# A gated cross-attention and expert block: batch 1's second first-chunk before y(2), loads and statistics in another order, one wait left out

**Trace summary.** One profiled execution on the slowest core, in us unless ns is written; L12 is line 12 of the kernel. 1 busy time (PEld: TensorE's weight loads), 2 busy tenths in 40 slices (PEclk: granted clock), 3 DMA queues, 4 the chain that ended last, 5 costly groups with the idle time before them and its releaser, 6 DMA issues.

```text
span 371.6 us, 6246 instructions
## 1 busy us (share of the span) xinstructions
PE 362.3 (97%) x2146; PEld 341.8 (92%) x2146; DVE 244.6 (66%) x722; ACT 170.0 (46%) x283; POOL 179.8 (48%) x114
## 2 busy tenths in 40 slices
PE   8999998999999999999999999999999999999996
PEld 7666887997999899999999989999999999999996
DVE  1389989899588747786576676766577765553401
ACT  1456986505824565434735258235664251044030
POOL 0029999048715863269513775058541781032510
PEclk9999999999999999999999999999999999999999
DMA  8999913315513370315504083131803110001102
GB/s 273 374 387 384 390 40 113 115 57 204 193 32 141 130 235 34 114 57 177 218 0 134 36 270 125 56 113 60 313 22 112 57 59 0 2 0 56 58 0 113
DMA packets 20866, 48.80 MB, mean 131 GB/s; under 512 B 2160, under 2 KB 6384, under 8 KB 20848
## 3 DMA queue, kind: packets, MB, share of 16 engines
q1 hardware_dynamic: 20528, 48.54, 36.8%
q10 hardware_dynamic: 320, 0.03, 0.1%
HBM read 40.18 MB, written 8.39 MB: 131 GB/s over the span
## 4 chain that ended last, share of the span: by engine, by line
PE 72%; POOL 9%; DVE 9%; issue 3%; DMA 2%; ACT 2%; SPq 1%; DVEq 0%; POOLq 0%; ACTq 0%
PE bank L1172 55%; PE bank L1182 8%; PE bank L1288 5%; POOL w_ext_lo L509 5%; PE bank L1258 3%; DMA x_first<-in_x 2%; DVE x L932 2%; DVE x_stats L938 2%; DVE x_stats L807 1%; POOL cd_lo L480 1%; POOL x_rstd L469 1%; POOL g_rstd L485 1%; POOL cs_lo L475 1%; POOL b_up_lo L532 1%; ACT y L624 1%
## 5 line engine op out<-in xcount | busy, mean ns | idle before, releaser
L1172 PE MATMUL bank<-w_ext_hi,xt_hi 128*128 128x384 f32 (+1 forms) x384 | 132.0, 344 | 0.9 <-POOL w_ext_lo L509 0.7
L1172 PE MATMUL bank<-w_ext_lo,xt_hi 128*128 128x384 f32 (+1 forms) x384 | 129.3, 337 | 0.0
L1172 PE MATMUL bank<-w_ext_hi,xt_lo 128*128 128x384 f32 (+1 forms) x384 | 129.2, 336 | 0.0
L1172 PEld LDWEIGHTS bank<-w_ext_hi,xt_hi 128*128 128x128 f32 x384 | 72.4, 188 | 2.2 <-POOL w_ext_lo L509 1.0
L1172 PEld LDWEIGHTS bank<-w_ext_hi,xt_lo 128*128 128x128 f32 x384 | 72.2, 188 | 0.3
L1172 PEld LDWEIGHTS bank<-w_ext_lo,xt_hi 128*128 128x128 f32 x384 | 72.1, 188 | 0.0
L503 POOL TENSOR_TENSOR fin<-fin,resid 128x1024 f32<-128x1024 f32 x15 | 36.0, 2398 | 33.0 <-ACT fin L650 19.8
L650 ACT ACTIVATE fin<-bank,fin_shift,fin_scale 128x384 f32<-128x384 f32 (+1 forms) x45 | 25.3, 632 | 40.0 <-PE bank L1288 25.8
L497 POOL TENSOR_TENSOR resid<-x,tf_bias 128x1024 f32<-128x1024 f32 x14 | 33.2, 2395 | 0.5
L624 ACT ACTIVATE y<-x,x_neg_mean 128x1024 f32<-128x1024 f32 x16 | 18.5, 1153 | 32.3 <-DVE x_var L945 31.6
L480 POOL TENSOR_TENSOR cd_lo<-cd_raw,cd_hi 128x1024 fp32r<-128x1024 f32 x10 | 23.8, 2400 | 18.8 <-ACT cd_hi L594 18.8
(11 more groups left out here) (140 smaller groups left out, 696.6 us busy)
## 6 DMA issues: line engine op xcount, KB each, us to landing
out<-fin SPq DMA_DIRECT2D x15, 512.0 KB, 2.8
cd_raw<-in_ctx_cols SPq DMA_DIRECT2D x14, 512.0 KB, 6.8
xd_raw<-in_x_cols SPq DMA_DIRECT2D x14, 512.0 KB, 7.6
cs_raw<-in_ctx SPq DMA_DIRECT2D x14, 512.0 KB, 4.7
x_w<-in_x SPq DMA_DIRECT2D x14, 512.0 KB, 3.3
w_ext_raw<-in_w_ext_t SPq DMA_DIRECT2D x4, 768.0 KB, 13.3
w_ext_raw<-in_w_ext_t SPq DMA_DIRECT2D x2, 784.0 KB, 11.6
cd_first<-in_ctx_cols SPq DMA_DIRECT2D x4, 256.0 KB, 4.6
```

The source lines that it names most:

```text
L1172: last = nc.tensor.matmul(dst, w_at(weights[a], k), m_at(moving[c], k), start=(k == 0 and (a, c) == PARTS[0]), stop=(k == steps - 1 and (a ...
```

**Starting point.**

| what | before |
|---|---|
| median of 3 runs | 373.28 us |
| the profiled execution, its time / its span | 373.39 / 371.6 us |
| TensorE (PE) matmuls busy | 362.3 us (97%) |
| VectorE (DVE) / ScalarE (ACT) / GpSimd (POOL) busy | 244.6 / 170.0 / 179.8 us |
| granted TensorE clock, every slice | full |
| DMA share from 20 to 37.5 us | 1.05 (385 GB/s) |
| PE busy in the 200 us from 140 to 340 | 200.0 us |
| `ACT y L624` of batch 0's second half ends (last input of the second pair of transposes) | 38.45 us |
| GpSimd's `x1_rstd` of batch 0 ends; VectorE's `fin_scale` starts | 46.53; 46.57 us |
| batch 1's `row_sums` ready on VectorE; TensorE's L1276 starts | 53.37; 53.56 us |
| one `w_ext_lo` on GpSimd (L509), mean | 1.18 us |

**Computes.**

```python
# per batch: x, ctx are 256 x 1024 (rows c, columns d)
t = Wt @ ctx;  p = Wp @ layernorm(x);  g = Wg @ ctx          # 256 x 256 weights
att = sum of p * g over each of 8 groups of 32 rows
y  = Wz_group @ (att * t), then group norm, * gn_w + gn_b, + ctx
x1 = x + tanh(g_xattn) * y
h  = layernorm(x1)
probs = softmax(h @ W_router.T); top 2 of 8, renormalised -> combine
lora = (combine * (h @ A.T)) @ B.T * 2                        # 8 experts, rank 16
out = x1 + tanh(g_ffn) * (h @ W_base.T + b_base + lora)
```

**Modification.**

- Load queue: the first half of weight chunk 0 (784 KB) goes ahead of batch 1's columns, `w_g` and `gn_wb`; the first half of chunk 1 ahead of batch 1's x.
- GpSimd: chunk 0's first low parts before batch 0's group root; the low part of `w_m` moves from the start to after batch 1's x1; batch 0's x1 root comes after all of chunk 1's low parts; the first output addition no longer waits for the low parts of batch 2's context columns.
- ScalarE: weight high parts earlier; all four `xt_high(1, .)` before `finish(0, 1)`.
- VectorE: `sum_inputs(0, 0)` before `att_sum(0, .)`; batch 1's last low parts and gate earlier; in the loop too, the next batch's x statistics before `hct_low(i-1, 1)`.
- TensorE: `first_chunk(1, 1)` after batch 2's gram, before y(2); weighted(2) after y(2); `sum_means(2)` in the middle of a chunk of `rest(1, 0)`.

```diff
 def v_bank(b, m):
-            at = bank[0 if is_batch(b, 0) else 1 if is_batch(b, 1) else 3]
+            at = bank[0 if is_batch(b, 0) else 1 if is_batch(b, 1, 2) else 3]
...
 @block.sync
+            load_half(0, 0)
             load_cols(1, (0,))
             sp.dma_start(w_g[:, :, :], wg.rearrange("(t p) c -> p t c", p=P)).then_inc(wg_loaded, 16)
             sp.dma_start(gn_wb[:, :, :], gn_cols).then_inc(gn_loaded, 16)
             load_cols(1, (1,))
-            load_half(0, 0)
             for t in range(T):
                 load_ctx(1, t)
             load_half(0, 1)
+            load_half(1, 0)
             for t in range(T):
                 load_x(1, t)
-            for n in (1, 2):
-                for h in range(2):
-                    load_half(n, h)
+            load_half(1, 1)
+            load_half(2, 0)
+            load_half(2, 1)
...
 @block.gpsimd
             rstd_x(0)
-            pool.wait_ge(wm_hi, 1)
-            nc.gpsimd.tensor_tensor(w_m[1] ... ).then_inc(wm_ready, 1)
+            half_low(0, 0)
             rstd_group(0)
-            half_low(0, 0)
             half_low(0, 1)
-            half_low(1, 0, 2)
+            half_low(1, 0)
             rstd_x(1)
-            half_low(1, 0, 2, 2)
+            half_low(1, 1)
             rstd_x1(0)
-            half_low(1, 1)
             half_low(2, 0)
             half_low(2, 1)
...
             rstd_group(1)
+            pool.wait_ge(x1_ready, count(T, 1, T))
+            pool.wait_ge(wm_hi, 1)
+            nc.gpsimd.tensor_tensor(w_m[1] ... ).then_inc(wm_ready, 1)
...
-            pool.wait_ge(cd_lo_ready, split_count(2, 2, 2))
             add(0, 0)
...
 @block.scalar
+            half_high(0, 0)
             act.wait_ge(wm_copied, 1)
...
-            half_high(0, 0)
...
             x1_center(0, 0)
+            half_high(1, 0)
             xt_high(0, 0)
             xt_high(0, 1)
             x1_center(0, 1)
-            half_high(1, 0)
...
-            xt_high(1, 0)
-            xt_high(1, 1)
+            for q in range(NQ):
+                xt_high(1, q)
             finish(0, 1)
             scale_s(2, 0)
             scale_s(2, 1)
-            xt_high(1, 2)
-            xt_high(1, 3)
...
 @block.vector
             y_stat(0, 2)
+            sum_inputs(0, 0)
             dve.wait_ge(wg_loaded, 16)
             att_sum(0, 0)
...
-            sum_inputs(0, 0)
             group_var(0)
...
+            sum_inputs(2, 0)
+            xt_low(1, 2)
+            xt_low(1, 3)
             ctx_low_early(2, 0)
...
             y_stat(2, 1)
+            fin_scalars(1)
+            gate(1, 0)
+            y_stat(2, 2)
+            y_stat(2, 3)
             att_sum(2, 0)
...
                 new_residual(i)
+                if prepare:
+                    next_stats(i + 1)
                 hct_low(i - 1, 1)
...
 @block.tensor
+                    elif t == 0 and is_batch(b, 1) and n == 1:
+                        ffn_chunk(b, t, dst, n, range(0, KH))
+                        sum_means(b + 1)
+                        ffn_chunk(b, t, dst, n, range(KH, KD))
...
             first_chunk(1, 0)
+            transposes(1, (2, 3))
             pe.wait_ge(banks_read, banks_read_by(0, 0))
             ctx_rows(2)
             next_gram(2)
-            transposes(1, (2, 3))
+            first_chunk(1, 1)
             pe.wait_ge(wm_ready, 1)
             y_pair(2, 0)
+            pe.wait_ge(sn_lo_ready, split_count(T, 2, T))
+            y_pair(2, 2)
             pe.wait_ge(wp_ready, 1)
             weighted(2)
-            y_pair(2, 2)
-            pe.wait_ge(att_part, count(T, 2, T))
-            first_chunk(1, 1)
-            sum_means(2)
             step_end(2)
```

More of the change, by code:

```diff
@@ L503, in add, with half_low @@
                 nc.gpsimd.tensor_tensor(fin[:, :], fin[:, :], resid[:, t, :], ALU.add).then_inc(added, 1)
-            def half_low(n, h, steps=KH, first=0):
+            def half_low(n, h):
                 pool.wait_ge(chunk_hi, 2 * n + h + 1)
                 hi, lo = w_ext[n]
-                for k in range(h * KH + first, h * KH + first + steps):
+                for k in range(h * KH, (h + 1) * KH):
                     nc.gpsimd.tensor_tensor(lo[:, k, :], w_ext_raw[n][:, k, :], hi[:, k, :].bitcast(F32),
@@ L517, in _ @@
             rstd_x(0)
-            pool.wait_ge(wm_hi, 1)
-            nc.gpsimd.tensor_tensor(w_m[1][:, :, :], w_m_full[:, :, :], w_m[0][:, :, :].bitcast(F32),
-                                    ALU.subtract).then_inc(wm_ready, 1)
+            half_low(0, 0)
             rstd_group(0)
-            half_low(0, 0)
             half_low(0, 1)
-            half_low(1, 0, 2)
+            half_low(1, 0)
             rstd_x(1)
-            half_low(1, 0, 2, 2)
+            half_low(1, 1)
             rstd_x1(0)
-            half_low(1, 1)
             half_low(2, 0)
@@ L548, in _ @@
             rstd_group(1)
+            pool.wait_ge(x1_ready, count(T, 1, T))
+            pool.wait_ge(wm_hi, 1)
+            nc.gpsimd.tensor_tensor(w_m[1][:, :, :], w_m_full[:, :, :], w_m[0][:, :, :].bitcast(F32),
+                                    ALU.subtract).then_inc(wm_ready, 1)
             pool.wait_ge(wp_hi, 1)
@@ L731, in ends @@
             def ends(i, prepare):
-                exps(i - 1, 0)
+                if not is_batch(i, 2):
+                    exps(i - 1, 0)
                 if prepare:
@@ L778, in _ @@
             scale_s(2, 1)
-            xt_high(1, 2)
-            xt_high(1, 3)
             sn_high(2, 0)
             sn_high(2, 1)
-            for n in range(PAIRS):
-                y_copy(2, n)
+            y_copy(2, 0)
+            y_copy(2, 1)
+            exps(1, 0)
+            y_copy(2, 2)
+            y_copy(2, 3)
             operands(3)
@@ L1082, in _ @@
             cd_low_early(2, 1)
[L1083 to L1087, removed]
+            x_stat(2, 0)
+            x_scalars(2, 0)
+            sum_inputs(2, 0)
+            xt_low(1, 2)
+            xt_low(1, 3)
+            ctx_low_early(2, 0)
+            x_stat(2, 1)
+            x_scalars(2, 1)
+            sum_inputs(2, 1)
+            ctx_low_early(2, 1)
             x_shifts(2)
@@ L1090, in _ @@
             center_s(2, 1)
-            xt_low(1, 2)
-            xt_low(1, 3)
             sn_low(2, 0)
@@ L1096, in _, with next_stats @@
             y_stat(2, 1)
+            fin_scalars(1)
+            gate(1, 0)
+            y_stat(2, 2)
+            y_stat(2, 3)
             att_sum(2, 0)
             att_sum(2, 1)
-            y_stat(2, 2)
-            y_stat(2, 3)
             y_means(2)
-            def next_inputs(b):
+            def next_stats(b):
                 for t in range(T):
@@ L1106, in next_inputs @@
                     x_scalars(b, t)
+            def next_inputs(b):
                 sum_inputs(b, 0)
@@ L1111, in ends @@
             def ends(i, prepare):
-                fin_scalars(i - 1)
-                gate(i - 1, 0)
+                if not is_batch(i, 2):
+                    fin_scalars(i - 1)
+                    gate(i - 1, 0)
                 group_means(i)
```

**After the run.** The kernel now needs 1.4% more time.

| what | before | changed |
|---|---|---|
| median, 7 runs each | 373.17 us (372.35 to 373.63) | 378.91 us (375.81 to 380.53) |
| ratio of the times, 95% interval | | 1.0145 (1.0113 to 1.0176) |
| the profiled execution, time / span | 373.39 / 371.6 us | 375.81 / 374.0 us |
| mean granted TensorE clock | 1.0 (the profiled execution) | 0.99 to 0.995 (all seven) |

The change makes the kernel 1.5% slower. The profiled execution of the changed kernel is the fastest of its seven; the six others took 378.75 to 380.53 us.

The account below looks back on a forecast made before the run. TensorE was taken to bound the kernel, without a gap from 140 to 340 us, so only earlier gaps count. Won 3.2 us, lost 2.6 us (2.1 in batch 0's x1 chain, 0.5 at batch 1's means): -0.6, 372.7 us, range 371.1 to 374.5.

Parts of the forecast that it names:

- the late group means: Batch 0: gn_wb landing near 23.5 us holds VectorE 1.5 us, sum_inputs(0, 0) adds 1.3; TensorE waits about 2.5 us more.
- the 0.5 us for batch 1's means: In the middle: GpSimd's later batch 0 x1 root delays VectorE's fin_scale; means come some 0.5 us after TensorE wants them.
- 1.1 us of older gaps: TensorE's existing gaps before batch 0's transposes, 1.1 us, which part of the longer wait at the means would only move.
- the chain of batch 0's x1: Early, after batch 0's means: the x1 chain was to end about 2.1 us later, counted as a loss.
- the 0.9 us before y(2): TensorE's gap before y(2): first_chunk(1, 1), over 4 us of work, would fill it, winning 0.9 us.
- The waits of 1.0 and 0.7 us for GpSimd's weight splits: TensorE's gaps before batch 0's chunks and LoRA product: GpSimd's splits, ending about 2 us sooner, would close both.
- 0.6 us before y(3): TensorE's gap before y(3): the earlier statistics of batch 3 should close it, winning 0.6 us.
- the 3.2 us that were foreseen: Sum of TensorE gaps to be won: 0.7 and 1.0 at weight splits, 0.9 before y(2), 0.6 before y(3).
- the statistics moved up in the loop: In the loop: statistics ahead of hct_low should be neutral, as the LoRA product needs it one chunk, about 4 us, later.

Follow-up runs that it names:

- the part around batch 2 alone: Kernel before plus first_chunk(1, 1) ahead of y(2), weighted(2) behind, sum_means(2) inside a chunk, gate ahead of last y copies, addition without its wait: 375.44 us, ratio 1.0053.
- The second traced execution: The changed kernel run once more with no edit: 379.33 us, span 377.5; the kernel before took 373.68 us on the same chip.

**Why the prediction was wrong.**

The forecast was 372.7 us in a range of 371.1 to 374.5, faster likelier than slower; the kernel took 378.91 against 373.17 us. Of its terms the late group means were mis-sized and the 0.5 us for batch 1's means did not come; two losses were not in it, TensorE's clock and the wait behind the moved chunk.

**Main cause: batch 0's group means come late, behind a 2 KB load.** The 784 KB weight half was put ahead of it. With the early part of the change alone (order of loads, weight splits, `w_m`, `sum_inputs(0, 0)`) the kernel took 377.54 against 373.68 us, 3.9 of the 5.7 us of the whole; with that part and the small load (`gn_wb`, the group norm's weights) put ahead of the weight half it took 372.65, on a chip where the kernel before took 373.55. The prediction had this chain, and its first link was right: landing foreseen near 23.5, measured about 22.8 and 23.1 us in two executions; VectorE held 1.5 us, as forecast. TensorE's gap at the means, foreseen as 2.5 us more than before, was 1.5 us in one execution of the changed kernel and 3.3 in the other, against 0.2 before.

**The term that was mis-sized: what this gap costs.** The prediction let 1.1 us of older gaps absorb part of it and put the chain of batch 0's x1 2.1 us late. It left TensorE's clock out, at nothing and without a reason. After the 3.3 us wait the granted clock was 0.60 and 0.54 from 28 to 32 us, which loses 1.7 us more. The rows of TensorE's timeline show it: in the execution of 379.33 us

```profile
27.61 0.39 PE L1288 MATMUL bank<-row_sums,group_ones 128*128 128x4 f32 x2 [3.29 <-DVE row_sums L884]
27.85 3.23 PE L1214 MATMUL bank<-cd_raw,xd_raw 128*128 128x256 f32 x8
...
42.49 1.09 PE L1270 MATMUL bank<-ident,y 128*128 128x128 f32 x8 [0.51 <-DVE xt_lo L954]
```

and before the change

```profile
24.83 0.39 PE L1276 MATMUL bank<-row_sums,group_ones 128*128 128x4 f32 x2 [0.19 <-DVE row_sums L882]
25.07 1.97 PE L1202 MATMUL bank<-cd_raw,xd_raw 128*128 128x256 f32 x8
...
38.51 1.09 PE L1258 MATMUL bank<-ident,y 128*128 128x128 f32 x8 [0.51 <-DVE xt_lo L952]
```

Eight matmuls took 3.23 in place of 1.97 us. The slower TensorE then delays the variances that batch 0's x1 waits for, so the second pair of transposes starts 4.0 us late (42.49 against 38.51), where 2.1 were forecast. Of the 1.1 us of older gaps only the 0.6 before the first pair absorbed something; the 0.5 before the second is still there. In the fastest execution the wait was 1.5 us, the clock stayed full there, both older gaps were absorbed (the second pair started at 39.12 us, 0.6 late), and the kernel took 375.8 us.

**The step that was missing: the wait behind the moved chunk.** `first_chunk(1, 1)`, over 4 us, was counted as a filler for the 0.9 us before y(2). It did fill them. But it had also been the cover between y(2) and batch 1's remaining chunks, and in its shadow VectorE took the y statistics, the means, the gate and the low parts down to `hct_lo`. Without it TensorE reached the LoRA product 1.9 us ahead of `hct_lo`, then ran at half clock (1.6 us lost). With the part around batch 2 alone the kernel took 375.44 against 373.68 us; with the chunk back behind y(2) and all else of that part kept, 373.80, on a chip where the kernel before took 373.55. The move also let VectorE's low parts of batch 3's x columns run beside GpSimd's of the context columns: 5.04 us against 3.13 before, 1.9 us more. How the wait divides between this collision and the missing cover was not tried apart. In the changed kernel TensorE also waited 0.5 us for the last y copy, which now stands behind the gate's exponential; the part around batch 2 alone has the same order and shows no such wait. The prediction checked `hct_low` only for the loop, not for batch 2's step.

**Terms that came out.** The waits of 1.0 and 0.7 us for GpSimd's weight splits, 0.9 us before y(2) and 0.6 us before y(3) are all gone, together the 3.2 us that were foreseen. The 0.5 us for batch 1's means, expected from GpSimd's later x1 root, did not come: no wait stands there. Nothing speaks against the statistics moved up in the loop being neutral, as forecast: TensorE has no gap from 140 to 340 us, and the other two parts already make 3.9 + 1.8 = 5.7 us, if they add up.

**A smaller loss.** The wait before batch 1's first chunk grew from 0.2 to 1.1 us. VectorE's `xd_lo` ahead of it took 1.95 and not 1.21 us while GpSimd worked on `w_p_lo` and the first addition, which the change had put there. With the early part alone, where that addition is not moved, it is 1.2 us and `xd_lo` takes 1.97, so it belongs to `w_m_lo` and `w_p_lo`; that it is their doing was argued from the timeline and not tried by itself.

**The account.** The second traced execution (379.33 us) is 377.5 - 371.6 = 5.9 us longer in its span. Its new waits over those of before are 3.1 (means), 1.9 (`hct_lo`), 0.9 (`xt_lo`) and 0.5 us (last y copy), and 1.7 + 1.6 us are lost to the clock: 9.7 us. The closed waits give back 3.2 us, and the 0.6 us before batch 0's first transposes went as well. 9.7 - 3.8 = 5.9 us. This holds for that execution: three of the seven first runs took 378.9 us at a mean clock of 0.995 and not its 0.990, so they lost less to the clock and more elsewhere, which no trace shows.

**What to carry to other kernels.**

A small load that an in-order engine waits for belongs ahead of the big ones in the queue: look up who uses each load next before you put something in front of it. Work moved to fill a gap of TensorE leaves a hole where it stood: add up what the other engines did in its shadow, link by link, before you count the gap as won. Price a new TensorE gap as the gap plus what the clock may take behind it: here gaps of 1.9 to 3.3 us cost up to 1.7 us more each.

**What the runs showed of the hardware.**

- After a wait of 1.9 us the clock was at 0.50 for some 2 us, at 110 us in the changed kernel. It fell as well after the 2.1 us wait at 123.7 us of the kernel that took the `xd_lo` pair behind `hct_lo` (0.53 and 0.62), after the 2.8 us of the early part alone (0.68 and 0.50) and after the 3.3 us of the changed kernel's second execution (0.60 and 0.54). After waits of 0.9, 1.1, 1.2 and 1.5 us it stayed at 1.00. Neither is certain: one run of the batch-2 part alone had a mean clock of 1.0 and took 374.75 us, the others 0.994 or 0.995 and 375.27 to 376.11; and two of 19 runs of the kernel before, whose longest wait in its trace is 1.2 us, had 0.995 (374.67 and 374.79 us, median 373.55).
- VectorE's `TENSOR_TENSOR` with both inputs in SBUF took 1.2 us alone and 2.5 beside GpSimd's (each the mean of a pair). VectorE's and GpSimd's timelines of the changed kernel:

```profile
101.91 5.04 DVE L835 TENSOR_TENSOR xd_lo<-xd_raw,xd_hi 128x1024 fp32r<-128x1024 f32 x2
```

```profile
100.11 5.75 POOL L481 TENSOR_TENSOR cd_lo<-cd_raw,cd_hi 128x1024 fp32r<-128x1024 f32 x2 [3.84 <-ACT cd_hi L594]
```

Apart, the pairs take 2.35 and 4.76 us, 7.1 in sum; overlapped they run from 100.11 to 106.95, that is 6.8 us, so hardly anything was gained by the overlap. The Trainium skill, "SBUF — State Buffer", section "Who interferes with whom", says that a VectorE instruction with two SBUF inputs contends with a GpSimd instruction that reads SBUF, by an exclusive lock; the trace agrees.
